# Layer-norm statistics combined on GpSimd, late weights on one queue, and new orders for the first rounds of a graph-attention kernel

## What was changed

`bn_aggr` is gone. GpSimd joins the two halves itself, for all four norms, in nine steps in place of four; the inverse deviation and offset are then formed as before, with factors of C carried along:

```diff
             def inverse_deviation(b, i):
-                pool.wait_ge(S[step][p], count(step, b, 2 * T))
+                halves, m2 = stat[i][p], gap[i][p]
+                pool.wait_ge(S[step][p], count(step, b, T))
-                nc.gpsimd.tensor_scalar(var, mv[:, :, 1], EPS, None, ALU.add)
-                nc.gpsimd.tensor_scalar(offset, mv[:, :, 0], -1.0, None, ALU.mult)
-                nc.gpsimd.tensor_tensor(rstd, var, minus_half, ALU.pow)
-                nc.gpsimd.tensor_tensor(offset, offset, rstd, ALU.mult)
+                nc.gpsimd.tensor_tensor(m2, halves[:, :, 1], halves[:, :, 4], ALU.subtract)
+                nc.gpsimd.tensor_tensor(mv, halves[:, :, 1:3], halves[:, :, 4:6], ALU.add)
+                nc.gpsimd.tensor_tensor(var, m2, m2, ALU.mult)
+                nc.gpsimd.tensor_scalar(var, var, C / 4.0, C * EPS, ALU.mult, ALU.add)
+                nc.gpsimd.tensor_scalar(offset, mv[:, :, 0], -0.5 * C ** 0.5, None, ALU.mult)
+                nc.gpsimd.tensor_tensor(var, var, mv[:, :, 1], ALU.add)
+                nc.gpsimd.tensor_tensor(var, var, minus_half, ALU.pow)
+                nc.gpsimd.tensor_scalar(rstd, var, C ** 0.5, None, ALU.mult)
+                nc.gpsimd.tensor_tensor(offset, offset, var, ALU.mult)
 ...
             def statistics(b, i):
                 for t in range(T):
                     nc.vector.bn_stats(stat[i][p][:, t, :], src[p][:, t, :]).then_inc(S[step][p], 1)
-                dve.wait_ge(S[step][p], count(step, b, 2 * T, T))
-                for t in range(T):
-                    nc.vector.bn_aggr(mv[i][p][:, t, :], stat[i][p][:, t, :]).then_inc(S[step][p], 1)
```

All late weights go by SyncE's queue, and `prepare_hand` moves behind VectorE's four attention tiles of graph 0:

```diff
-            for dst, src in weights[0::2]:
+            for dst, src in weights:                  # SyncE
                 sp.dma_start(dst, src).then_inc(w_loaded, 16)
 ...
-            act.wait_ge(first_loaded, W_FIRST)        # ScalarE
-            for dst, src in weights[1::2]:
-                act.dma_start(dst, src).then_inc(w_loaded, 16)
 ...
             def opening_rounds():                     # VectorE
-                prepare_hand(at[0])
                 local_max1(at[0])
                 arguments1(at[0])
                 clamp1(at[0])
 ...
                 weights1(at[0], 3)
+                prepare_hand(at[0])
                 normalise1(at[0], 0)
```

The bf16 parts of queries and keys of graph 0 get a place of their own (in `probs`), so that the first-layer attention tiles of graph 2 no longer wait until those parts are stacked:

```diff
+        def parts(b):
+            return first_parts if opening(b) else qk_parts[b[1]]
 ...
-                        dve.wait_ge(S["stacked"][p], count("stacked", former(a), 16 * 2 * len(Q_TERMS)))
+                        if opening(former(a)):
+                            dve.wait_ge(S["gat2_made"][p], count("gat2_made", former(a), 2))
+                        else:
+                            dve.wait_ge(S["stacked"][p], count("stacked", former(a), 16 * 2 * len(Q_TERMS)))
```

The repeated round is used for four rounds in place of seven. The opening of every engine is written out two rounds further and in a new order, and so are its banks and the score tiles whose mask VectorE applies. In the closing, one round is written out ahead of the old list; the list from there on is kept:

```diff
-FIRST_ROUND, LAST_ROUND = 6, 13
+FIRST_ROUND, LAST_ROUND = 8, 12
 ...
 MASKED_AT = {
-    0: (1, 2, 3, 4, 5, 6, 9, 10, 11, 12, 13, 14), 9: (0, 1, 2, 3, 4, 5, 6, 8, 9, 12, 13, 14),
+    0: (0, 1, 3, 5, 6, 8, 9, 10, 11, 12, 13, 14), 1: (0, 1, 2, 3, 4, 5, 6, 8, 10, 11, 12, 13, 14),
+    9: (0, 1, 2, 3, 4, 5, 6, 8, 9, 12, 13, 14), 12: (0, 1, 2, 3, 4, 5, 6, 8, 9, 10, 11, 12, 13),
```

More of the change, by code:

```diff
@@ L17 @@
 EPS = 1e-5
+LN_STEPS = 9
 SCALE = D ** -0.5
@@ L199, in gnn_kernel @@
         rstd = [pair(f"rstd{i}", [P, T]) for i in range(4)]
-        offset = [pair(f"offset{i}", [P, T]) if i in ACT_NORMS else None for i in range(4)]
+        gap = [pair(f"gap{i}", [P, T]) for i in range(4)]
+        offset = [pair(f"offset{i}", [P, T]) for i in range(4)]
+        first_parts = (probs[:, 1, 0:2, :, :].rearrange("p a b n -> p (a b) n")[:, 0:3, :].bitcast(BF16)
+                       .rearrange("p s (i n) -> p i s n", i=2))
         same_head = probs[:, 0, 0, 0, 0:P]
@@ L459, in opening_rounds @@
                 load_x(at[5])
+                stack_high(at[3])
+                stack_mid(at[3])
+                stack_low(at[3])
+                shift_queries(at[3])
+                load_x(at[6])
+                load_xT(at[8])
+                store_out(at[0])
+                stack_high(at[4])
+                stack_mid(at[4])
+                stack_low(at[4])
+                shift_queries(at[4])
+                load_xT(at[9])
+                store_out(at[1])
+                load_x(at[7])
             def one_round(a, b, c, d, e, f, g):
@@ L623, in inverse_deviation @@
[L623 to L627, removed]
-                                        ).then_inc(S[made][p], 1)
[L629 to L632, removed]
+                nc.gpsimd.tensor_tensor(mv[i][p][:, :, :], halves[:, :, 1:3], halves[:, :, 4:6], ALU.add
+                                        ).then_inc(S[made][p], 1)
@@ L771, in closing_rounds @@
             def closing_rounds():
+                inverse_deviation(at[7], 1)
+                add_bias2(at[7])
+                residual3(at[6])
+                low_part(at[9], 0)
+                low_part(at[9], 1)
+                row_terms2(at[10])
+                keep_x1(at[8])
+                affine1(at[7], 0)
+                affine1(at[7], 1)
+                mask_arguments2(at[10], 0)
+                mask_arguments2(at[10], 1)
+                inverse_deviation(at[6], 3)
+                inverse_deviation(at[7], 2)
+                finish_gat1(at[11], 0)
+                inverse_deviation(at[10], 0)
+                finish_gat1(at[11], 1)
+                residual1(at[8])
+                affine2(at[7])
+                query_cols(at[10])
                 residual3(at[7])
@@ L1021, in high_part @@
                 act.wait_ge(S[("q_made", "k_made")[i]][p], count(("q_made", "k_made")[i], a))
-                nc.scalar.copy(qk_parts[p][:, i, 0, :], side("qk"[i], a)[:, :]
+                nc.scalar.copy(parts(a)[:, i, 0, :], side("qk"[i], a)[:, :]
                                ).then_inc(S["high_ready"][p], 1)
@@ new lines, in opening_rounds @@
+                low_branch2(at[4], 1)
+                low_branch2(at[4], 2)
+                low_branch2(at[4], 3)
+                exp_scores(at[2], 8)
+                copy_y1T(at[1])
+                copy_v(at[3])
+                take_group(at[2], 0)
+                exp_scores(at[2], 9)
+                relu_hid(at[1])
+                relu_out1(at[6], 0)
+                relu_out1(at[6], 1)
+                exp_scores(at[2], 10)
+                exp_scores(at[2], 11)
+                exp_att2(at[4], 0)
@@ new lines, in opening_rounds @@
+                factors1(at[5])
+                copy_h1(at[6], 0)
+                exp_att2(at[4], 1)
+                exp_scores(at[2], 12)
+                exp_scores(at[2], 13)
+                exp_scores(at[2], 14)
+                exp_scores(at[2], 15)
+                positive2(at[4], 0)
+                positive2(at[4], 1)
+                elu_twice2(at[4], 0)
+                normalise(at[1], 2, 0)
+                positive1(at[5], 0)
+                exp_scores(at[3], 0)
+                elu_twice2(at[4], 1)
@@ new lines, in opening_rounds @@
+                positive1(at[5], 1)
+                normalise(at[0], 3, 0)
+                elu_twice1(at[5], 0, 0)
+                exp_scores(at[3], 1)
+                normalise(at[0], 3, 1)
+                elu_twice1(at[5], 0, 1)
+                positive1(at[5], 2)
+                normalise(at[1], 2, 1)
+                exp_scores(at[3], 2)
+                positive1(at[5], 3)
+                copy_h1(at[6], 1)
+                elu_twice1(at[5], 1, 0)
+                take_group(at[2], 1)
@@ new lines, in opening_rounds @@
+                copy_h1(at[6], 2)
+                exp_scores(at[3], 3)
+                elu_twice1(at[5], 1, 1)
+                normalise(at[4], 0, 0)
+                copy_h1(at[6], 3)
+                normalise(at[4], 0, 1)
+                exp_scores(at[3], 4)
+                copy_x1T(at[4])
+                exp_scores(at[3], 5)
+                exp_scores(at[3], 6)
+                exp_scores(at[3], 7)
+                high_part(at[4], 0)
+                factors1(at[6])
+                high_part(at[4], 1)
@@ new lines, in opening_rounds @@
+                relu_out2(at[5])
+                exp_scores(at[3], 8)
+                copy_h2(at[5], 0)
+                copy_h2(at[5], 1)
+                normalise(at[2], 1, 0)
+                copy_v(at[4])
+                exp_scores(at[3], 9)
+                normalise(at[2], 1, 1)
+                exp_scores(at[3], 10)
+                copy_y1T(at[2])
+                take_group(at[3], 0)
+                relu_out1(at[7], 0)
+                exp_scores(at[3], 11)
+                relu_out1(at[7], 1)
@@ new lines, in opening_rounds @@
+                exp_scores(at[3], 12)
+                relu_hid(at[2])
+                low_branch2(at[5], 0)
+                low_branch2(at[5], 1)
+                low_branch2(at[5], 2)
+                low_branch2(at[5], 3)
+                exp_scores(at[3], 13)
+                exp_scores(at[3], 14)
+                copy_h1(at[7], 0)
```

(336 more changed lines are left out.)

1165 lines of the change are left out of this document (715 added, 450 removed), and 47 rows, old and new, of tables (MASKED_AT, SIDE_AT).

## The program it belongs to

```python
def _gat(inp, adj_mask, W, a):
    h = inp @ W
    f1 = h @ a[:F_, 0]; f2 = h @ a[F_:, 0]
    e = leaky_relu(f1[:, :, None] + f2[:, None, :], 0.2)
    if adj_mask is not None: e = where(adj_mask[None] > 0, e, NEG_INF)
    return elu(einsum('bij,bjf->bif', softmax(e, axis=2), h))

out = relu(x @ mlp1_w + mlp1_b);   residual = out
out = elu(_gat(relu(out), None, W_fc, a_fc)) + residual
out = relu(out @ mlp2_w + mlp2_b); residual = out
out = relu(elu(_gat(relu(out), adj, W_hand, a_hand)) + residual)
x1 = layernorm(x + out)                                   # norm 0
q, k, v = split(x1 @ w_qkv)                               # 8 heads of 16
t = softmax(where(adj > 0, q @ k.T / 4, -1e9)) @ v
y1 = layernorm(x1 + t) * g1 + b1                          # norm 1
y2 = layernorm(y1 + relu(y1 @ w1 + m1) @ w2 + m2) * g2 + b2   # norm 2
result = layernorm(x1 + y2)                               # norm 3
```

## The kernel as it stood

| | |
|---|---|
| median of 3 runs | 791.29 us (791.06 to 792.85) |
| profiled execution | 791.13 us, its span 789.3 us |
| TensorE matmul busy | 733.3 us, 93% |
| VectorE busy | 654.7 us, 83% |
| ScalarE busy | 657.1 us, 83% |
| GpSimd busy | 465.7 us, 59% |
| chain that ended last | TensorE 82%, VectorE 6%, ScalarE 3%, GpSimd 3% |
| mean granted TensorE clock | 0.978 |

### One profiled run, no edit

One profiled execution on the slowest core, in us unless ns is written; L12 is line 12 of the kernel. 1 busy time (PEld: TensorE's weight loads), 2 busy tenths in 40 slices (PEclk: granted clock), 3 DMA queues, 4 the chain that ended last, 5 costly groups with the idle time before them and its releaser, 6 DMA issues.

```text
span 789.3 us, 13453 instructions
## 1 busy us (share of the span) xinstructions
PE 733.3 (93%) x4261; PEld 451.9 (57%) x4261; DVE 654.7 (83%) x1555; ACT 657.1 (83%) x1155; POOL 465.7 (59%) x646
## 2 busy tenths in 40 slices
PE   4878799999999999999999999999999999999951
PEld 2655655666575756657575757565575656554220
DVE  3656579898999999999999999979988999878732
ACT  2355588789989898989989898998989899999952
POOL 8444335454747566664747476555756476678565
PEclk9999999999999999999999999999999999999975
DMA  7000303220303021030303021110301220032000
GB/s 253 16 2 14 108 1 94 60 62 4 105 15 107 16 64 58 22 88 28 94 15 107 15 84 39 51 44 15 108 15 42 69 77 18 15 94 76 21 13 27
DMA packets 36631, 42.54 MB, mean 54 GB/s; under 512 B 4160, under 2 KB 29888, under 8 KB 36288
## 3 DMA queue, kind: packets, MB, share of 16 engines
q1 hardware_dynamic: 35552, 40.65, 17.3%
q10 hardware_dynamic: 992, 0.86, 0.4%
HBM read 12.13 MB, written 4.19 MB: 21 GB/s over the span
## 4 chain that ended last, share of the span: by engine, by line
PE 82%; DVE 6%; ACT 3%; POOL 3%; issue 2%; DMA 2%; SPq 0%; DVEq 0%; ACTq 0%; POOLq 0%
PE oacc L2753 14%; PE side L2609 14%; PE sc L2732 13%; PE side L2538 10%; PE side L2664 7%; PE side L2586 6%; PE side L2627 3%; PE side L2688 3%; PE side L2576 3%; PE sc L2730 3%; PE side L2640 2%; PE side L2784 2%; PE side L2776 2%; DVE probs L1956 2%; PE side L2696 1%
## 5 line engine op out<-in xcount | busy, mean ns | idle before, releaser
L1956 DVE TENSOR_TENSOR probs<-sc,neg_heads 128x1024 f32<-128x1024 f32 x207 | 247.5, 1213 | 12.0 <-PE sc L2732 9.1
L1049 ACT ACTIVATE probs<-probs 128x1024 f32<-128x1024 f32 x207 | 214.5, 1055 | 3.0 <-DVE probs L1956 1.9
L2732 PE MATMUL sc<-Qs,Ks 99*128 99x512 bf16 x512 | 157.4, 380 | 1.0 <-ACT probs L1049 0.9
L2753 PE MATMUL oacc<-probs,v 128*32 128x512 f32 x1024 | 125.2, 599 | 0.0
L2609 PE MATMUL side<-h,att 128*128 128x257 f32 x512 | 121.4, 382 | 0.8 <-ACT low L982 0.8
L2609 PEld LDWEIGHTS side<-h,att 128*128 128x128 f32 x512 | 94.9, 190 | 26.1 <-issue 8.3
L572 POOL TENSOR_TENSOR pos<-pos,neg 128x512 f32<-128x512 f32 x32 | 41.5, 1300 | 83.1 <-ACT neg L957 82.8
L610 POOL TENSOR_TENSOR low<-low,neg_T 128x1024 f32<-128x1024 f32 x32 | 67.8, 2138 | 24.5 <-DVE low L1826 24.5
L2732 PEld LDWEIGHTS sc<-Qs,Ks 99*128 99x128 bf16 x512 | 47.2, 98 | 61.0 <-issue 20.8
L620 POOL TENSOR_SCALAR var<-mv 128x4 f32<-128x4 f32 x64 | 15.1, 235 | 108.5 <-DVE mv L1932 107.3
L1083 ACT ACTIVATE y1n<-attn,offset,rstd 128x128 f32<-128x128 f32 x128 | 54.7, 487 | 24.6 <-POOL offset L631 24.6
(11 more groups left out here) (152 smaller groups left out, 1476.2 us busy)
## 6 DMA issues: line engine op xcount, KB each, us to landing
Qs<-att SPq DMA_DIRECT2D x96, 128.0 KB, 2.4
Ks<-att SPq DMA_DIRECT2D x96, 128.0 KB, 2.4
xT<-in_x_cols_dram SPq DMA_DIRECT2D x16, 256.0 KB, 2.7
x_nat<-in_x_dram SPq DMA_DIRECT2D x16, 256.0 KB, 2.9
out_dram<-y1n SPq DMA_DIRECT2D x16, 256.0 KB, 2.0
probs<-in_adj_rows_dram SPq DMA_DIRECT2D x1, 1024.0 KB, 8.8
probs<-in_adj_cols_dram SPq DMA_DIRECT2D x1, 1024.0 KB, 11.3
probs<-in_attention_rows_dram SPq DMA_DIRECT2D x1, 384.0 KB, 4.8
```

The lines of the kernel that those rows point to most:

```text
L1049: nc.scalar.activation(probs[:, unit % 2, s, :, :], src, ACT.Exp, scale=SCALE).then_inc(S["probs_ready"][p], 1)
L1956: nc.vector.tensor_tensor(probs[:, unit % 2, s, :, :], sc[k % 2][:, :, :], neg_heads[:, 2 * jp:2 * jp + 2, :], ALU.add).then_inc(S["masked ...
L2732: last = nc.tensor.matmul(sc[k % 2][:, i, :], Ks[p][:, g * GH + s, j * P:(j + 1) * P], Qs[p][:, g * GH + s, :], start=on_vector(b, k), sto ...
L2753: last = nc.tensor.matmul(oacc[s * STRIP:(s + 1) * STRIP, :], v[p][:, 2 * jp + i, g, s, :], probs[:, unit % 2, s, i, :], start=(jp == 0 an ...
```

## On the chip

The kernel now needs 1.6% more time.

The changed kernel takes 804.31 us (median of 4 runs, 802.95 to 804.97) against 791.34 us before (4 runs): a ratio of 1.0158, 95% interval 1.0138 to 1.0177. It is 13 us slower; 786.8 us was predicted, and the measured time lies outside the range of 780 to 795. The profiled execution took 804.86 us, its span 803.1 us.

What follows compares the result with a forecast made beforehand. TensorE was taken to bound the middle (busy 99.99 of 100 us from 300 to 400 us), with room at the ends. Sum: 791.3 - 6.5 (opening) + 3 (end) - 1 (middle) = 786.8 us, range 780 to 795.

Steps and rivals of the forecast that it cites:

- The opening, -6.5 us: First 100 us, TensorE idle 25 us: late-weight preparation moved off the chain and idle filled, less two longer norms; -6.5 us together.
- 2.4 + 5 us: Opening: 2.4 us from preparing late weights behind the four attention tiles; 5 us guessed for private buffer, earlier bound, new orders.
- the allowance for the longer norms: Opening: two first norms on the chain each get longer, set against the gains; 0.9 us allowed.
- A norm's path grows by 0.6 us: Each norm, statistics to offset: 1.2 us more on GpSimd against 0.6 us less on VectorE, +0.6 us.
- The end, +3 us: Kernel's end, closing order old: three longer norms and one that only blocks GpSimd (+1.2) add 3 us.
- The middle, -1 us, since VectorE has less to do: TensorE-bound middle: VectorE has 24.5 us less, GpSimd some 75 more; -1 us where TensorE waits a little.
- The way to the other side, about 799 us: About ten rounds: in-order GpSimd's 1.2 us ahead of products TensorE awaits shows once each, +12 us; chance of slower 0.20.

## Afterwards

### Why the prediction was wrong

The main cause of the slowdown is the new join of the half statistics: put back to the aggregate on VectorE, with all else as changed, the kernel takes 786.8 us in place of 804.3, and put alone into the kernel before, the new join makes that 17.0 us slower (809.77 against 792.81). It does so mainly by latency, not by load: five small GpSimd steps behind each norm cost 4.3 us, the same steps ahead of it 16.7 us.

By the traces the changed kernel lost 13.8 us against before: the opening gave 0.7, the middle (five repeated rounds and the closing rounds) took 10.5 and the end 4.0. Forecast were -6.5, -1 and +3 us, so most of the miss lies in the middle and a third of it in the opening.

- *The opening, -6.5 us.* It became only 0.7 us shorter (280.9 us to graph 4's first head product against 281.6). Of its two parts the reordering came near what was forecast for it (2.4 + 5 us), the allowance for the longer norms did not. New orders, weights on one queue and the private place of the first parts together give 6.0 us when the old join is kept (786.80 against 792.81). Of this the first maximum of f2, no longer behind the preparation of late weights, starts at 15.93 us in place of 18.29, the 2.4 us that were forecast; 3.6 us are left for the rest, where 5 were guessed. How these divide among orders, banks, masks and the buffer was not tried. For two longer norms 0.9 us were allowed (2.4 + 5 less 6.5), and that was too little: with the new join in the new orders, graph 4's first head product comes 4.5 us later than with the old join (280.9 against 276.4), at the same granted clock of 0.94 in the first 110 us. Which norms cost these 4.5 us stays open.
- *A norm's path grows by 0.6 us.* Right in size: 0.71 us from first statistic to normalise, since five more steps and their gaps add 1.27 us on GpSimd, while VectorE's four aggregates (0.39 us together) and the hand-over behind them go.
- *The end, +3 us.* Near: from graph 15's first head product to the end the kernel takes 54.1 us in place of 50.1 us. The old join put back for norm 3 alone gives 2.1 us of it back, for norm 1 alone 1.8 us.
- *The middle, -1 us, since VectorE has less to do.* This is the step that failed. Measured against the old join in the same orders, the five repeated rounds lose 2.3 us (220.6 against 218.3) and the closing rounds lose 8.0 us (247.5 against 239.5). The relief of VectorE (24.5 us of aggregates; its busy time fell by 16.2) bought nothing that shows in the rounds: with the old join for norm 3 alone VectorE is still spared the aggregates of three norms, and a round takes 43.65 us, where it took 43.66 before. The prediction read "TensorE busy 99.99 of 100 us" as TensorE alone being the limit, with room elsewhere. But ScalarE stood idle 2.13 us in each round for norm 3's offset, and behind it in its order is the relu that frees TensorE's bank. When that wait grew to 2.87 us, the ring through statistics, GpSimd, ScalarE and TensorE became longer than TensorE's own work: the chain of waits of 300 to 520 us, all of it on TensorE before, ran mostly through the other engines, and the round went from 43.66 to 44.13 us. Only about 0.27 us of the added 0.74 were free. The old join put back for norm 3 alone brings the round back to 43.65 us and the kernel to 796.8 us; for norm 1 alone it leaves the round at 44.1 and brings 800.0 us.
- *The way to the other side, about 799 us.* The mechanism of this rival, GpSimd's longer norms showing once in each round, is what happened, with 0.46 us in a repeated round and more in the closing ones, in place of an even 1.2 us; it was given a chance of 0.20 only, and chains of norms were counted at the two ends alone.

The cost in the closing rounds is shown, its split is not complete: of 8.0 us, the old join for norm 3 alone gives 2.6 back and for norm 1 alone 2.0. The remaining 3.4 us belong to norms 0 and 2, or come back only when several norms have the old join; that was not tried. Nor was the share of mere occupation of GpSimd fixed; five steps behind each norm, 0.80 us, cost 4.3 us, where the join adds 1.27 us a norm.

TensorE's busy share hid all this. In the stretch of 300 to 400 us it is 99.99 before, 99.67 after, and 99.57 with the old join in the new orders, though the second has the longer round and the third the same as the first. The Trainium skill (Perfetto Trace Analysis, "Identifying the Most-Contended Engine") calls the busy share of matmuls a poor measure of how close a kernel is to TensorE's roofline. No run here measured that distance; what the traces show is that the share does not order these kernels by the length of their rounds.

### What to carry to other kernels

In a kernel of fixed engine orders, moving work from a busy engine to an idle one can be paid for by the latency that it adds to the engine that waits next, as here. So look in each repeated round for the longest wait of an in-order engine (here ScalarE, 2.13 us on GpSimd) and ask what stands behind it. Measure rounds by the distance between two equal instructions; the busy share of TensorE did not show a loss of one per cent here. A change that bundles a new arithmetic with new orders should be split first: here one half was worth 6 us and the other cost 17.

### What the runs showed of the hardware

- GpSimd's small steps took the same time for 4 elements a partition (204 ns) and for 8 (206 ns); a pow on 4 took 1037 ns. Steps that depend on nothing start 0.15 us apart (median; five took 0.80 us), while a step that waits for the one before starts only about 0.08 us after its end.
- The granted clock of TensorE in the first 110 us varied between runs, 0.92 to 1.00, where the kernel feeds it with gaps; from 100 us to past 700 us it was 1.00 in the kernels before and after.
- VectorE was relieved of 256 aggregates (24.5 us) and became 16 us less busy over the span; no repeated round became shorter.
